# Graph layers on one core: attention kept in PSUM, and a node pass that subtracts TensorE's sum

## The chip, the cores and the metric

The kernel runs on 1 core of one Trainium2 chip. The metric is the device time of one execution in microseconds; lower is better. Engines are named as the profile names them: PE is TensorE's matmul side and PEld its weight loads, DVE is VectorE, ACT is ScalarE, POOL is GpSimd, SP is SyncE.

## The reference

A graph of 50000 nodes with 256 features and 25000 edges goes through four layers, each followed by a layer normalisation: attention with queries and keys, a hypergraph convolution, attention in the style of GAT, and a graph convolution with a batch norm. The two places that the change touches are these:

```python
def _prelu(x, a): return jnp.where(x >= 0, x, a * x)
# hypergraph layer, end:
h = _hconv(h, W2, b2, src, dst, n) + x
return _prelu(h, a)
# third layer:
Wh = (x @ W.T).reshape(n, H, C)
e = leaky_relu(e_src + e_dst, negative_slope=0.2)
e_exp = jnp.exp(e - e_max[dst])
alpha = e_exp / (denom[dst] + 1e-16)
agg = segment_sum(alpha[:, :, None] * Wh[src], dst)
return elu(agg.reshape(n, H * C))
# around both:
x = _layernorm(x + layer(x, ...))
```

## The kernel before

The program is a row of stages with a barrier between them: sorting the edges, an attention pass (`dot_pass`), a node pass, four `sum_pass` stages of the hypergraph layer, its node pass (`node_pass` with kind "hyper", called node1), the GAT attention (`gat_pass`, called gat2), one more `sum_pass`, and two last passes over the nodes.

**node1** walks over 65 groups of 768 rows (six tiles of 128 x 256) and a rest of 80 rows. In each group SP loads the rows `x` and their indices, ACT fills `g_in` with a default row (`fill`, L1475), and POOL replaces the rows that have an edge sum by six indirect DMAs (L1501). PE forms 2x + g in PSUM by two matmuls for each pair of tiles (`double_group`, L1550 and L1551), alternating between two sets of three banks, `turn_ps` and `y_ps`. DVE adds g and x in SBUF over all six tiles at once (`add`, L1663). ACT takes the negative part of that (`bend`, L1585), and DVE joins it with the banks (`join`, L1672): res = half * (1 - a) + (2x + g). Then come statistics, roots and reciprocals for two layer normalisations in a row (L1683, L1695, L1606, L1689, L1701 for the first; L1707, L1712, L1589, L1718 for the second), the first one applied by ACT (`norm_rows`, L1612), the second by DVE (`norm_again`, L1726), and two stores. Each engine runs its own list of steps; a number such as (-1, `norm_rows`) says that in step g it treats group g-1. Four slots of `x`, `g_in` and `res` go round. A slot of `x` and `g_in` is free when `ready` says that `join` is done with the group; `ready` is counted once for a group.

**gat2** walks over 49 chunks of 512 edges, sorted by target, with all steps written out (no loop). POOL fetches source and target rows (eight indirect DMAs, L1829) and nine steps later scatters a finished chunk (four, L1845); a fetch waits until PE has turned the chunk three before. PE turns the rows (L1887), ACT copies them to SBUF (L1948, L1952), PE forms scores (L1905) and values (L1912), ACT copies the values out of PSUM (`copy_values`, L1962). DVE's step is: `exponents` of chunk c-1 (L2007 to L2019, with a running maximum by a scan, L2012), `denominators` of c-2 (scan L2026), `invert`, `numerators` of c-2 (for each half a product `part`, L2044, and a scan into `acc`, L2047), `divide` of c-3 after PE has turned `acc` back (L1931, L2056), `raise_rows` of c-4 (L2065), `lower_rows` of c-4 (L2071), statistics, and reciprocals of c-5. ACT gives the exponentials through SP's DMA round trip (`spread_heads`, L1868 and L1872), the negative part and exponential of ELU (`elu_part`, L1973 and L1975) and the normalised rows (L1984).

All order between engines is by semaphores written by hand. The orders that the change rewrites are the lists at the end of each engine's block.

## Time and profile before

| what | value |
|---|---|
| median of 3 runs | 6087.7 us (6080.07 to 6090.04) |
| the profiled execution | 6102.3 us, span 6100.6 us |
| node1 in it | about 3236 to 3862 us |
| gat2 in it | about 3860 to 4772 us |
| DVE, POOL, PE busy over the span | 77%, 60%, 77% |
| mean granted TensorE clock | 0.88 |

A row of the windows gives, for a stretch, its length, the busy time of PE, PEld, DVE, ACT and POOL with the number of their instructions, then the granted TensorE clock, the DMA engines' busy share and their rate. A row of the groups has the line, engine and operation, what is written from what, the shape, the count, and behind the bar the busy time and the mean duration. A row of the timeline has the start, the duration (for merged rows of the whole lot, "x3"), the engine and the line; in brackets stands how long the engine sat idle before it and what released it. "issue" is idle time in which the engine waited for nothing that the profile shows. Durations of neighbouring DVE instructions overlap a little: the next one starts before the recorded end of the last, unless it waits for its result.

### The profile page before, as it was taken

The page shows a single profiled execution, that of the slowest core. Times are in us where ns is not written, and L with a number is a line of the kernel's source. Part 1 is how long each engine was busy: PE and PEld are TensorE (multiplying, and loading weights), DVE is VectorE, ACT ScalarE, POOL GpSimd, SP SyncE. Part 2 cuts the span into 40 slices and gives each one's busy share as a digit, 9 for nine tenths or more (in the row PEclk, how much of TensorE's full clock was granted, in tenths as well). Part 3 has the DMA queues.
Part 4 walks back from the last instruction along what each step waited for, and adds up shares of the span by engine and source line. Part 5 has one row for each costly group of instructions (what it writes and reads, how often), then busy time and mean ns, then how long its engine had stood idle before and what let it go on. Part 6 is the DMA issues. An engine that isn't in the chain of part 4 may idle for free. (4 is left out here: it accounts for less than half of the span.)

```text
span 6100.6 us, 87937 instructions
## 1 busy us (share of the span) xinstructions
PE 4685.5 (77%) x20762; PEld 3056.5 (50%) x20762; DVE 4689.8 (77%) x11129; ACT 2884.3 (47%) x5658; POOL 3632.0 (60%) x3345
## 2 busy tenths in 40 slices
PE   7899969999799887658656777676766488998665
PEld 2455434444388776547553222233333476676555
DVE  8999947666567644974577999687787578998998
ACT  0588823333267622223104777466666333333777
POOL 0477757777700076767676777688777676775000
PEclk9999979999899999679877888788888799999777
DMA  7222245555499876767676878555555476776998
GB/s 310 70 47 48 46 128 156 152 152 151 131 335 364 312 212 195 227 194 227 196 226 222 298 298 298 178 145 135 140 145 141 142 227 207 230 227 216 330 336 297
DMA packets 608830, 1234.41 MB, mean 202 GB/s; under 512 B 178196, under 2 KB 400294, under 8 KB 608708
## 3 DMA queue, kind: packets, MB, share of 16 engines
q1 hardware_dynamic: 263284, 480.55, 27.8%
q10 hardware_dynamic: 191856, 439.37, 18.7%
q0 software_dynamic: 153568, 313.14, 18.1%
q8 instruction: 43, 0.70, 0.0%
q14 instruction: 79, 0.65, 0.0%
HBM read 813.28 MB, written 492.25 MB: 214 GB/s over the span
## 5 line engine op out<-in xcount | busy, mean ns | idle before, releaser
L1501 POOL DMA_INDIRECT node_g<-sums,node_idx x782 | 882.8, 1129 | 279.2 <-issue 230.9
L918 DVE TENSOR_TENSOR_SCAN hyp_acc<-hyp_keep,hyp_acc,hyp_turn 128x512 f32<-128x512 bf16 x392 | 479.9, 1266 | 379.5 <-PE hyp_turn L874 379.5
L855 POOL DMA_INDIRECT hyp_rows<-sums,hyp_meta x588 | 591.2, 1005 | 246.8 <-issue 161.8
L855 POOL DMA_INDIRECT hyp_rows<-nodes,hyp_meta x196 | 197.2, 1006 | 521.0 <-DMA hyp_keep<-keep_dst 464.6
L874 PE MATMUL hyp_turn<-ident,hyp_rows 128*128 128x128 f32 x1568 | 281.6, 338 | 282.7 <-DMA hyp_rows<-sums,hyp_meta 222.8
L1612 ACT ACTIVATE node_res<-node_res,node_shift,node_rstd 128x256 f32<-128x256 f32 (+1 forms) x782 | 397.7, 587 | 70.2 <-DVE node_shift L1701 70.2
L874 PEld LDWEIGHTS hyp_turn<-ident,hyp_rows 128*128 128x128 f32 x1568 | 227.9, 174 | 342.7 <-DMA hyp_rows<-sums,hyp_meta 224.8
L887 PE MATMUL hyp_row<-w_W,hyp_acc 128*128 128x256 f32 x1568 | 362.9, 386 | 0.0
L594 POOL DMA_INDIRECT records_dst<-rec,rank x196 | 192.7, 983 | 283.2 <-ACT rank L524 230.8
L1533 PE MATMUL node_y<-w_Ws,node_x_T 128*128 128x256 f32 x1564 | 349.6, 380 | 0.3 <-DVE node_res L1659 0.3
L1533 PE MATMUL node_y<-wT_W_root,node_x_T 128*128 128x256 f32 x1564 | 349.2, 380 | 0.0
L994 ACT ACTIVATE hyp_res<-hyp_row,hyp_meta 128x256 f32<-128x256 f32 x392 | 164.3, 470 | 390.1 <-PE hyp_row L887 390.1
L1829 POOL DMA_INDIRECT gat_src_rows<-nodes,gat_meta x196 | 261.4, 1334 | 92.6 <-issue 58.3
L887 PEld LDWEIGHTS hyp_row<-w_W,hyp_acc 128*128 128x128 f32 x1568 | 296.8, 194 | 38.1
L1533 PEld LDWEIGHTS node_y<-w_Ws,node_x_T 128*128 128x128 f32 x1564 | 292.7, 191 | 38.0 <-DVE node_res L1659 0.7
L1533 PEld LDWEIGHTS node_y<-wT_W_root,node_x_T 128*128 128x128 f32 x1564 | 292.4, 190 | 38.1 <-DVE node_res L1659 0.9
L1659 DVE TENSOR_TENSOR node_res<-node_y,node_g 128x512 f32<-128x512 f32 x392 | 251.3, 682 | 47.2 <-PE node_y L1533 27.1
L2172 PE MATMUL final_turn<-ident,final_y 128*128 128x128 f32 (+1 forms) x782 | 159.5, 373 | 166.2 <-ACT final_z_T L2264 145.2
L1083 POOL DMA_INDIRECT att_src_rows<-in_x_dram,att_meta x196 | 239.4, 1221 | 63.1 <-issue 58.6
L1829 POOL DMA_INDIRECT gat_dst_rows<-nodes,gat_meta x196 | 230.4, 1175 | 59.7 <-issue 59.1
L1683 DVE BATCH_NORM_STATS2 node_stats<-node_res 128x6 f32<-128x256 f32 (+1 forms) x782 | 265.6, 408 | 0.1
L1601 ACT ACTIVATE node_half<-node_res 128x1536 f32<-128x1536 f32 x66 | 96.9, 1468 | 355.2 <-DVE node_res L1659 355.2
(416 smaller groups left out, 13540.1 us busy)
## 6 DMA issues: line engine op xcount, KB each, us to landing
sums<-hyp_res ACTq DMA_DIRECT2D x196, 512.0 KB
nodes<-node_res ACTq DMA_DIRECT2D x130, 768.0 KB
node_x<-nodes SPq DMA_DIRECT2D x130, 768.0 KB
att_spread<-expo SPq DMA_DIRECT2D x392, 128.0 KB
gat_spread<-expo SPq DMA_DIRECT2D x196, 256.0 KB, 5.1
delta<-fill_rows ACTq DMA_DIRECT2D x65, 768.0 KB
node_x<-in_x_dram SPq DMA_DIRECT2D x65, 768.0 KB
node_g<-delta SPq DMA_DIRECT2D x65, 768.0 KB
```

Source lines behind the costliest of these rows:

```text
L594: pool.indirect_dma_start(out=k.records[f], out_offset=bass.IndirectOffsetOnAxis(ap=rank[u][:, n:n + 1], axis=0), in_=rec[u][:, n, :], in_ ...
L855: pool.indirect_dma_start(out=rows[u][:, t, :], out_offset=None, in_=table, in_offset=bass.IndirectOffsetOnAxis(ap=meta[u][:, IDX + t:IDX ...
L874: ins = pe.transpose(turn_ps[u % WB][:, h, t * P:(t + 1) * P], rows[u][:, t, h * P:(h + 1) * P], k.ident[:])
L887: ins = pe.matmul(row_ps[u % WB][:, t, :], acc[u][:, h, at], matrix[:, h, :], start=(h == 0), stop=(h == H - 1))
L918: dve.tensor_tensor_scan(acc[u][:, h, :], keep[u][:], turn_ps[u % WB][:, h, :], acc[(u - 1) % SL][:, h, CH - 1:CH], ALU.mult, ALU.add).the ...
L1083: pool.indirect_dma_start(out=rows[:, t, :], out_offset=None, in_=table, in_offset=bass.IndirectOffsetOnAxis(ap=at[:, column + t:column + ...
L1501: pool.indirect_dma_start(out=g_in[u][0:parts, j, :], out_offset=None, in_=sums, in_offset=bass.IndirectOffsetOnAxis(ap=idx[u][0:parts, j: ...
L1533: ins = pe.matmul(y_ps[n][0:parts, j % 2, :], x_T[u % 2][:, n, j % 2, h * P:h * P + parts], matrix[:, h, :], start=(h == 0), stop=(h == H ...
L1612: ins = act.activation(res[u][0:parts, j, :], res[u][0:parts, j, :], ACT.Identity, bias=shift[u][0:parts, j:j + 1], scale=rstd[u][0:parts, ...
L1659: dve.tensor_tensor(res[u][0:parts, 2 * n:2 * n + w, :], y_ps[n][0:parts, 0:w, :], g_in[u][0:parts, 2 * n:2 * n + w, :], ALU.add).then_inc ...
L1683: ins = dve.bn_stats(stats[0:parts, j, :], res[u][0:parts, j, :])
L1829: pool.indirect_dma_start(out=rows[:, t, :], out_offset=None, in_=table, in_offset=bass.IndirectOffsetOnAxis(ap=at[:, column + t:column + ...
```

## The change

In **node1** DVE no longer adds g and x in SBUF. `add` now computes x - (2x + g) = -(x + g) with PE's sum read from PSUM, pair by pair, behind a wait for each bank; `bend` drops its factor of -1. `add` moves from the front of DVE's step to its end, and so does `bend` on ACT. `join` gives each pair of banks back by itself, and PE waits for them one by one. `fill` now waits for PE's use of `g_in`, SP's load for `added`. The second normalisation's scale comes from a second square root of the same variance (two roots on ACT, one reciprocal of 128 x 2 x 6 elements, one product `ratios`) in place of a product, a product, a root and a reciprocal.

In **gat2** the leaky maximum is written over the scores in PSUM and read there by the scan and the subtraction. The values are not copied by ACT: `part` is the bank of the values itself, multiplied in place, and the scan reads it there. `divide` works in place in the banks of the turned sums, `raise_rows` reads them in two halves and moves one step ahead (c-3), and ACT's negative part, now `elu_low`, reads the banks behind it; the exponential stays a step later (`elu_exp`). So PE's next `project` waits for the scan (`ran`), its next scores for `gapped`, its next `turn_back` for `lowered`. PE's two projections move to the end of its step, and so do `elu_low` and `norm_rows` on ACT.

```diff
-        std, rstd, shift = sb("std", [P, G]), sb("rstd", [P, G]), sb("shift", [P, G])
-        if hyper:
+        shift = sb("shift", [P, G])
+        if not hyper:
+            std, rstd = sb("std", [P, G]), sb("rstd", [P, G])
+        else:
             two_ident, bend_by = sb1("two_ident", [P, P]), sb1("bend_by", [P, 1])
-            twice, rsq, var2, std2, rstd2 = (sb("twice", [P, G, C]), sb("rsq", [P, G]), sb("var2", [P, G]),
-                                             sb("std2", [P, G]), sb("rstd2", [P, G]))
+            twice, ratio, eps_squared = sb("twice", [P, G, C]), sb("ratio", [P, G]), sb1("eps_squared", [P, 1])
+            stds, rstds = sb("stds", [P, 2, G]), sb("rstds", [P, 2, G])
+            std, rstd = [t[:, 0, :] for t in stds], [t[:, 0, :] for t in rstds]
...
-        ready = T("ready", 1, lead=SL)
+        ready = T("ready", PAIRS, lead=SL)
...
-        def rows_used(g):
-
-            return (ready.sem, ready.at(g)) if hyper else (added.sem, added.at(g))
...
-            engine.wait_ge(*rows_used(g - SL))
+            if hyper:
+                engine.wait_ge(mapped.sem, mapped.at(g - SL))
+            else:
+                engine.wait_ge(added.sem, added.at(g - SL))
...
-                    sp.wait_ge(*rows_used(g - SL))
+                    sp.wait_ge(added.sem, added.at(g - SL))
...
-                    pe.wait_ge(ready.sem, ready.at(g - 2))
...
                         to = both_ps[u % 2][n][0:parts, 0:w, :]
+                        pe.wait_ge(ready.sem, ready.at(g - 2, n + 1))
                         pe.matmul(to, two_ident[0:parts, 0:parts], x[u][at], start=True, stop=False)
                         pe.matmul(to, k.ident[0:parts, 0:parts], g_in[u][at], start=False, stop=True).then_inc(mapped.sem, 1)
...
-                    act.activation(half[u % 2][at], res[u][at], ACT.Relu, scale=-1.0).then_inc(bent.sem, 1)
-
-                def root_again(g, u, turn, parts, tiles):
-                    act.wait_ge(var2_ok.sem, var2_ok.at(g))
-                    act.activation(std2[u][0:parts, 0:tiles], var2[u][0:parts, 0:tiles], ACT.Sqrt,
-                                   bias=k.eps[0:parts, :]).then_inc(rooted2.sem, 1)
+                    act.activation(half[u % 2][at], res[u][at], ACT.Relu).then_inc(bent.sem, 1)
...
+                    if hyper:
+                        act.activation(stds[u][0:parts, 1, 0:tiles], mean_var[u][0:parts, 0:tiles, 1], ACT.Sqrt,
+                                       bias=eps_squared[0:parts, :], scale=1.0 + EPS)
                     act.activation(std[u][0:parts, 0:tiles], mean_var[u][0:parts, 0:tiles, 1], ACT.Sqrt,
...
-                    pipeline(act, SL, (AHEAD, partial(fill, engine=act)), (1, bend), (-1, norm_rows), (0, root),
-                             (-1, root_again), (-2, store_again))
+                    pipeline(act, SL, (AHEAD, partial(fill, engine=act)), (-1, norm_rows), (0, root), (1, bend),
+                             (-2, store_again))
...
+                    if hyper:
+                        dve.wait_ge(loaded[u].sem, loaded[u].at(turn))
+                    elif dense is None:
...
-                        dve.wait_ge(loaded[u].sem, loaded[u].at(turn))
-                        dve.tensor_tensor(res[u][at], g_in[u][at], x[u][at], ALU.add).then_inc(added.sem, PAIRS)
+                        for n in range(npairs(tiles)):
+                            w = len(pair_tiles(n, tiles))
+                            dve.wait_ge(mapped.sem, mapped.at(g, n + 1))
+                            ins = dve.tensor_tensor(res[u][0:parts, 2 * n:2 * n + w, :], x[u][0:parts, 2 * n:2 * n + w, :],
+                                                    both_ps[u % 2][n][0:parts, 0:w, :], ALU.subtract)
+                        ins.then_inc(added.sem, PAIRS)
...
-                    ins.then_inc(ready.sem, 1)
+                        ins.then_inc(ready.sem, 1 if n + 1 < npairs(tiles) else PAIRS - n)
...
-                    dve.reciprocal(rstd[u][at], std[u][at]).then_inc(inverted.sem, 1)
+                    if hyper:
+                        both = (slice(0, parts), slice(0, 2), slice(0, tiles))
+                        dve.reciprocal(rstds[u][both], stds[u][both]).then_inc(inverted.sem, 1)
...
-                def rstd_squared(g, u, turn, parts, tiles):
-                    at = (slice(0, parts), slice(0, tiles))
+                def ratios(g, u, turn, parts, tiles):
+
                     dve.wait_ge(inverted.sem, inverted.at(g, 1))
-                    dve.tensor_tensor(rsq[u][at], rstd[u][at], rstd[u][at], ALU.mult).then_inc(rsquared.sem, 1)
-
-                def variance_again(g, u, turn, parts, tiles):
-                    at = (slice(0, parts), slice(0, tiles))
-                    dve.wait_ge(rsquared.sem, rsquared.at(g))
-                    dve.tensor_tensor(var2[u][at], mean_var[u][0:parts, 0:tiles, 1], rsq[u][at], ALU.mult
-                                      ).then_inc(var2_ok.sem, 1)
-
-                def reciprocals_again(g, u, turn, parts, tiles):
-                    at = (slice(0, parts), slice(0, tiles))
-                    dve.wait_ge(rooted2.sem, rooted2.at(g))
-                    dve.reciprocal(rstd2[u][at], std2[u][at]).then_inc(inverted2.sem, 1)
+                    dve.tensor_tensor(ratio[u][0:parts, 0:tiles], std[u][0:parts, 0:tiles], rstds[u][0:parts, 1, 0:tiles],
+                                      ALU.mult).then_inc(related.sem, 1)
 
...
-                    dve.wait_ge(inverted2.sem, inverted2.at(g))
+                    dve.wait_ge(related.sem, related.at(g))
...
-                    pipeline(dve, SL, (-1, reciprocals), (1, add), (-1, shifts), (-1, rstd_squared), (0, join),
-                             (-1, variance_again), (-2, reciprocals_again), (0, statistics), (-2, norm_again),
-                             (0, aggregate))
+                    pipeline(dve, SL, (-1, reciprocals), (-1, shifts), (-1, ratios), (-2, norm_again), (0, join),
+                             (0, statistics), (0, aggregate), (1, add))
...
-        value = sb("value", [P, H, CH], slots=NEAR)
-        score, slight = sb("score", [heads, CH], slots=NEAR), sb("slight", [heads, CH], slots=NEAR)
+        slight = sb("slight", [heads, CH], slots=NEAR)
...
-        part, acc = sb1("part", [P, H, CH]), sb("acc", [P, H, CH], slots=NEAR)
+        acc = sb("acc", [P, H, CH], slots=NEAR)
         inv = sb("inv", [P, TPC, heads], slots=NEAR)
-        res, low = sb("res", [P, TPC, C], slots=NEAR), sb("low", [P, TPC, C], slots=NEAR)
+        low = sb("low", [P, TPC, C], slots=NEAR)
...
-        raised, fused = T("raised"), T("fused")
+        raised, fused = T("raised", 2), T("fused")
...
-                    pe.wait_ge(leaky.sem, leaky.at(c - 1))
+                    pe.wait_ge(gapped.sem, gapped.at(c - 1))
...
-                    pe.wait_ge(proj_out.sem, proj_out.at(c - 1, half + 1))
+                    pe.wait_ge(ran.sem, ran.at(c - 1, half + 1))
...
-                    pe.wait_ge(parted.sem, parted.at(c))
                     pe.wait_ge(ran.sem, ran.at(c))
-                    pe.wait_ge(divided.sem, divided.at(c - 1))
+                    pe.wait_ge(lowered.sem, lowered.at(c - 1))
...
-                written_out(SL, (0, turn_src), (-1, partial(project, half=0)), (0, turn_dst), (-1, partial(project, half=1)),
-                            (-3, turn_back), (-2, turn_denominators), (0, front_scores))
+                written_out(SL, (0, turn_src), (0, turn_dst), (-3, turn_back), (-2, turn_denominators), (0, front_scores),
+                            (-1, partial(project, half=0)), (-1, partial(project, half=1)))
...
-                def copy_values(c, u, turn, h):
-                    act.wait_ge(parted.sem, parted.at(c - NEAR))
-                    act.wait_ge(projected.sem, projected.at(c, h + 1))
-                    act.copy(value[u % NEAR][:, h, :], proj_ps[h][:]).then_inc(proj_out.sem, 1)
-
...
-                def elu_part(c, u, turn):
-                    act.wait_ge(divided.sem, divided.at(c))
+                def elu_low(c, u, turn):
                     act.wait_ge(fused.sem, fused.at(c - NEAR))
-                    act.activation(low[u % NEAR][:], res[u % NEAR][:], ACT.Relu, scale=-1.0).then_inc(lowered.sem, 1)
+                    for n in range(2):
+                        act.wait_ge(raised.sem, raised.at(c, n + 1))
+                        ins = act.activation(low[u % NEAR][:, 2 * n:2 * n + 2, :].rearrange("p t f -> p (t f)"), back_ps[n][:],
+                                             ACT.Relu, scale=-1.0)
+                    ins.then_inc(lowered.sem, 1)
+
+                def elu_exp(c, u, turn):
                     act.wait_ge(lowered.sem, lowered.at(c))
                     act.activation(low[u % NEAR][:], low[u % NEAR][:], ACT.Exp, scale=-1.0).then_inc(elu_e.sem, 1)
...
-                written_out(SL, (0, copy_src), (-1, partial(copy_values, h=0)), (0, copy_dst), (-1, partial(copy_values, h=1)),
-                            (-5, root), (-1, exponentials), (-4, elu_part), (0, fifth), (-6, norm_rows))
+                written_out(SL, (0, copy_src), (0, copy_dst), (-5, root), (-1, exponentials), (-4, elu_exp), (0, fifth),
+                            (-3, elu_low), (-6, norm_rows))
...
-                    dve.tensor_tensor(score[now][:], slight[now][:], score_ps[0:heads, :], ALU.max).then_inc(leaky.sem, 1)
+                    dve.tensor_tensor(score_ps[0:heads, :], slight[now][:], score_ps[0:heads, :], ALU.max
+                                      ).then_inc(leaky.sem, 1)
...
-                    dve.tensor_tensor_scan(top_m[now][:, 1:CH + 1], score[now][:], reset[u % FAR][:], top_m[before][:, CH:CH + 1],
+                    dve.tensor_tensor_scan(top_m[now][:, 1:CH + 1], score_ps[0:heads, :], reset[u % FAR][:], top_m[before][:, CH:CH + 1],
...
-                    dve.tensor_tensor(shifted[:], score[now][:], top_m[now][:, 0:CH], ALU.subtract).then_inc(gapped.sem, 1)
+                    dve.tensor_tensor(shifted[:], score_ps[0:heads, :], top_m[now][:, 0:CH], ALU.subtract).then_inc(gapped.sem, 1)
...
-                        dve.wait_ge(proj_out.sem, proj_out.at(c))
...
-                    dve.tensor_tensor(part[:, h, :], spread[now][:, h, 1, :], value[now][:, h, :], ALU.mult
+                    dve.wait_ge(projected.sem, projected.at(c, h + 1))
+                    dve.tensor_tensor(proj_ps[h][:], spread[now][:, h, 1, :], proj_ps[h][:], ALU.mult
                                       ).then_inc(parted.sem, 1)
                     dve.wait_ge(parted.sem, parted.at(c, h + 1))
-                    dve.tensor_tensor_scan(acc[now][:, h, :], spread[now][:, h, 0, :], part[:, h, :], acc[before][:, h, CH - 1:CH],
+                    dve.tensor_tensor_scan(acc[now][:, h, :], spread[now][:, h, 0, :], proj_ps[h][:], acc[before][:, h, CH - 1:CH],
                                            ALU.mult, ALU.add).then_inc(ran.sem, 1)
...
-                    dve.wait_ge(elu_e.sem, elu_e.at(c - NEAR))
                     for n in range(2):
                         dve.wait_ge(back.sem, back.at(c, n + 1))
                         at = slice(2 * n, 2 * n + 2)
                         dve.tensor_tensor(
-                            res[u % NEAR][:, at, :].rearrange("p t (n c) -> p (t n) c", n=heads),
+                            back_ps[n][:].rearrange("p (m c) -> p m c", c=CPH),
                             back_ps[n][:].rearrange("p (m c) -> p m c", c=CPH),
                             inv[u % NEAR][:, at, :].rearrange("p t n -> p (t n)").unsqueeze(2)
                             .to_broadcast([P, 2 * heads, CPH]), ALU.mult).then_inc(divided.sem, 1)
...
-                    dve.wait_ge(divided.sem, divided.at(c))
                     dve.wait_ge(turned.sem, turned.at(c))
-                    dve.scalar_tensor_tensor(dst_rows[u][:], res[u % NEAR][:], 0.0, dst_rows[u][:], ALU.max, ALU.add
-                                             ).then_inc(raised.sem, 1)
+                    for n in range(2):
+                        rows = dst_rows[u][:, 2 * n:2 * n + 2, :].rearrange("p t f -> p (t f)")
+                        dve.wait_ge(divided.sem, divided.at(c, n + 1))
+                        dve.scalar_tensor_tensor(rows, back_ps[n][:], 0.0, rows, ALU.max, ALU.add).then_inc(raised.sem, 1)
...
                 written_out(SL, (-1, exponents), (-2, denominators), (-3, invert), (-2, partial(numerators, h=0)),
-                            (-2, partial(numerators, h=1)), (-3, divide), (-4, raise_rows), (-4, lower_rows),
+                            (-2, partial(numerators, h=1)), (-3, divide), (-3, raise_rows), (-4, lower_rows),
                             (-4, statistics), (-4, aggregate), (-5, reciprocals), (-5, shifts))
```

## Rows read from the trace of the kernel before

**Rows 1.** Page, part 1: each engine's busy us, share, instructions.
```profile
PE 4685.5 (77%) x20762; PEld 3056.5 (50%) x20762; DVE 4689.8 (77%) x11129; ACT 2884.3 (47%) x5658; POOL 3632.0 (60%) x3345
```

**Rows 2.** Windows: node1; all of gat2; gat2 early; gat2 steady.
```profile
3300.00:3800.00 500.00, 356.41 (x671) 142.82 (x670) 463.52 (x1504) 354.09 (x557) 397.94 (x336) 0.88 0.80 299
3860.00:4772.00 912.00, 598.95 (x2156) 290.92 (x2156) 705.86 (x1326) 558.03 (x735) 706.81 (x588) 0.82 0.51 137
3945.00:4032.00 87.00, 66.35 (x263) 29.92 (x262) 83.99 (x161) 65.09 (x85) 70.54 (x55) 0.93 0.58 152
4100.00:4680.00 580.00, 393.01 (x1404) 194.90 (x1403) 458.95 (x864) 361.94 (x479) 463.26 (x384) 0.83 0.52 141
```

**Rows 3.** Timeline of one group's step in node1.
```profile
3529.59 0.19 DVE L1689 RECIPROCAL node_rstd<-node_std 128x6 f32<-128x6 f32 x1 [0.37 <-ACT node_std L1606]
...
3530.07 1.76 DVE L1663 TENSOR_TENSOR node_res<-node_g,node_x 128x1536 f32<-128x1536 f32 x1 [0.29 <-DMA node_g<-sums,node_idx]
...
3530.59 2.13 POOL L1501 DMA_INDIRECT node_g<-sums,node_idx  x1 [0.30 <-issue]
...
3531.90 2.06 DVE L1672 SCALAR_TENSOR_TENSOR node_res<-node_half,node_bend_by,node_y 128x512 f32<-128x512 f32 x3
...
3533.02 1.00 POOL L1501 DMA_INDIRECT node_g<-sums,node_idx  x1 [0.30 <-issue]
...
3539.07 1.76 DVE L1663 TENSOR_TENSOR node_res<-node_g,node_x 128x1536 f32<-128x1536 f32 x1 [0.30 <-DMA node_g<-sums,node_idx]
```

**Rows 4.** Line L1501, 3236 to 3862: ns min/median/max, first and last start.
```profile
L1501 POOL DMA_INDIRECT node_g<-sums,node_idx x391: 965/1006/2587, 3248.1 to 3830.2; - x196
```

**Rows 5.** Groups by line in the sum passes, 2130 to 3236.
```profile
L855 POOL DMA_INDIRECT hyp_rows<-sums,hyp_meta x588 | 591.2, 1005 | 246.8 <-issue 161.8 <-DMA hyp_keep<-keep_src 52.2 <-DMA hyp_keep<-keep_dst 27.7
L918 DVE TENSOR_TENSOR_SCAN hyp_acc<-hyp_keep,hyp_acc,hyp_turn 128x512 f32<-128x512 bf16 x392 | 479.9, 1266 | 379.5 <-PE hyp_turn L874 379.5
```

**Rows 6.** Timeline of DVE in the first node pass.
```profile
1849.60 1.29 DVE L1659 TENSOR_TENSOR node_res<-node_y,node_g 128x512 f32<-128x512 f32 x2
...
1853.98 0.51 DVE L1695 BATCH_NORM_AGGREGATE node_mean_var<-node_stats 128x2 f32<-128x6 f32 x6 [0.15 <-DVE node_stats L1683]
```

**Rows 7.** Line L927, written to PSUM and to SBUF: ns min/median/max.
```profile
L927 DVE SCALAR_TENSOR_TENSOR hyp_row<-hyp_row,hyp_meta,row_b x196: 480/484/494, 2428.3 to 2683.6; 128x256 f32<-128x256 f32 x196
L927 DVE SCALAR_TENSOR_TENSOR hyp_res<-hyp_row,hyp_meta,row_b x196: 455/473/477, 2988.7 to 3237.8; 128x256 f32<-128x256 f32 x196
```

**Rows 8.** Timelines of gat2: first and fortieth chunk's scatter; one long issue.
```profile
3982.55 1.03 POOL L1845 DMA_INDIRECT nodes<-gat_dst_rows,gat_meta  x1 [0.30 <-issue]
...
4308.13 1.28 DVE L2047 TENSOR_TENSOR_SCAN gat_acc<-gat_spread,gat_acc,gat_part 128x512 f32<-128x512 f32 x1
...
4308.45 1.78 POOL L1829 DMA_INDIRECT gat_src_rows<-nodes,gat_meta  x1 [0.30 <-issue]
...
4694.78 1.03 POOL L1845 DMA_INDIRECT nodes<-gat_dst_rows,gat_meta  x1 [0.30 <-issue]
```

**Rows 9.** Groups by line and shape in gat2.
```profile
L2047 DVE TENSOR_TENSOR_SCAN gat_acc<-gat_spread,gat_acc,gat_part 128x512 f32<-128x512 f32 x98 | 126.5, 1290 | 3.4
...
L2044 DVE TENSOR_TENSOR gat_part<-gat_spread,gat_value 128x512 f32<-128x512 f32 x98 | 66.6, 680 | 5.5 <-issue 4.1 <-DMA gat_spread<-expo 1.3
...
L2026 DVE TENSOR_TENSOR_SCAN gat_den<-gat_expo,gat_den 4x512 f32<-4x512 f32 x49 | 62.0, 1266 | 0.0
L2012 DVE TENSOR_TENSOR_SCAN gat_max<-gat_score,gat_max,gat_reset 4x512 f32<-4x512 f32 x49 | 62.0, 1266 | 0.0
L2071 DVE SCALAR_TENSOR_TENSOR gat_dst_rows<-gat_low,gat_dst_rows 128x1024 f32<-128x1024 f32 x49 | 60.5, 1235 | 106.7 <-ACT gat_low L1975 106.1
```

**Rows 10.** Timelines of PE in gat2: eight turns twice, a projection.
```profile
3871.07 1.97 PE L1887 MATMUL gat_turn<-ident,gat_src_rows 128*128 128x128 f32 x8 [30.33 <-DMA gat_src_rows<-nodes,gat_meta]
...
4312.05 1.09 PE L1887 MATMUL gat_turn<-ident,gat_src_rows 128*128 128x128 f32 x8 [0.81 <-DMA gat_src_rows<-nodes,gat_meta]
...
4312.98 1.88 PE L1912 MATMUL gat_proj<-gat_src_T,wT_W 128*128 128x512 f32 x4
```

12 lines of the change are left out of this document (7 added, 5 removed).

## The prediction

> **What bounds the kernel now.** The page comes first: DVE and PE are busy for 77% of the span, POOL for 60% [rows 1]. Such shares mix stages with different limits, and the change touches two stages alone, so each is read by itself, first by its windows, then by waits and timeline.
>
> In node1 the stretch from 3300 to 3800 holds 336 POOL instructions, busy 397.94 us [rows 2]. Each has 0.30 us of issue in front of it [rows 3], so POOL's queue fills 397.94 + 336 x 0.30 = 498.7 of 500 us: POOL is the bound. DVE is busy 463.52 us and waits in each step a little for a root (0.37) and for a gather that POOL issued (0.29) [rows 2, 3]. A group's step lasts from 3530.07 to 3539.07, 9.00 us [rows 3]. In it five issues take 1.01 + 0.30 = 1.31 us, the sixth 2.13 + 0.30 = 2.43; the sum is 8.98. The long one starts at 3530.59, inside DVE's addition of two SBUF tiles (3530.07 to 3531.83), and ends 0.89 us after it [rows 3]. The median issue is 1.006 us [rows 4], the mean in this stretch 397.94/336 = 1.184 [rows 2]: 336 x 0.178 = 60 us, or 1.07 for each of its 56 groups, of such delay. An issue beside `join` (from 3531.90, one operand in PSUM), at 3533.02, takes 1.00 [rows 3].
>
> In gat2 the same reckoning for 4100 to 4680 gives 463.26 + 384 x 0.30 = 578.5 of 580 us: POOL again [rows 2]. Its mean issue is 463.26/384 = 1.206 us against some 1.0. From the first chunk's scatter (3982.55) to the fortieth's (4694.78) pass 39 steps in 712.2 us, 18.26 each [rows 8]. A long issue looks as before: a DVE scan with two SBUF inputs runs from 4308.13 to 4309.41, the issue that starts at 4308.45 takes 1.78 and ends 0.82 after the scan [rows 8]. The counter-test is the sum passes: 588 issues beside scans of 1266 ns, of which one input lies in PSUM (`hyp_turn`), have a mean of 1005 [rows 5]. So what costs POOL time is a DVE instruction with two SBUF inputs under way when an issue starts. What DVE could do if POOL did not bind is seen early in gat2, where POOL has no scatters yet: 83.99 busy of 87 us; its 161 instructions there, at 27 a chunk (1326 in 49), are 5.95 chunks, so a step is 14.6 us [rows 2].
>
> **node1, part by part.** POOL: the only long DVE instruction with two SBUF inputs goes, so six issues cost 6 x 1.31 = 7.86 us instead of 8.98. DVE then is next. Its list without waits is 9.00 - 0.37 (root) - 0.30 (gather) = 8.33 us [rows 3]. Edits, start to start:
> - `add` now takes 1.68 us for 1536 columns (3530.07 to the next instruction). After: three instructions with PSUM in. Two of the first node pass's take 1.29 with a last one of 0.68, so 0.61 each, 1.8 in all [rows 6]; by `join`'s pace, three in 2.06, it would be 1.97 [rows 3]. I take the same operation's: +0.13, bound +0.30.
> - out go two products and a reciprocal, 0.08 + 0.08 + 0.10 start to start, in comes a product: -0.18. The reciprocal's six more elements: nothing to 0.03.
> - instructions that stood apart now wait for their neighbour's result: aggregation right behind statistics (0.15 us idle in the first node pass [rows 6], and the overlap of 0.08 lost), statistics behind `join` and `norm_again` behind `ratios` (0.1 each), shifts behind the reciprocal (0.03): +0.45, bounds 0 and 0.6.
> - the root's wait goes, since `add` now lies over both roots (0.3 + 0.28 us on ACT against 1.8).
>
> Sum 8.33 + 0.13 - 0.18 + 0.45 = 8.7 us, against 9.0: 65 x 0.28 = 18 us less. The bounds are 8.2 and 9.0. The page "Perfetto Trace Analysis" of the Trainium skill, section Optimizing Scalar/DVE Operations, gives DVE an access overhead of about 60 ns on SBUF and 125 ns on PSUM; by it the three additions are `join`'s 1.97, the step 8.9 and the gain 7 us. The row of the same operation is nearer, so I stay with 0.61.
>
> What is queued behind the new waits: `add` waits for PE's bank (`mapped`), and behind it stand the next step's reciprocals. PE does a group ahead, since its banks come free in `join` of the step before, some 6 us before the additions start; its work is 6 pairs of 1.02 at full clock, started 0.86 apart. `bend` (1.48 on ACT) starts at the end of `add`, and 2.3 us of reciprocals and `norm_again` lie before the `join` that needs it. ACT's `fill` moves behind `bend` and the store's issue; POOL gets a slot some 20 us before its group is added and needs 7.9 + landing + PE. At the start PE's first group at half clock delays the first `add` by about 6 us; the shorter drain (no second root's round) gives about that back. I count 18 - 2 = 16.
>
> **gat2, part by part.** POOL: two-SBUF-input work in a chunk is now the maximum's scan 1.27, its subtraction 0.68, the denominators' scan 1.27, two products of 0.68, two scans of 1.29, `raise_rows` (same form and size as `lower_rows`) and `lower_rows` 1.24 each [rows 9]: 9.7 us. Afterwards the denominators and `lower_rows` alone, 2.5 us. An issue ends about 0.85 after such an instruction instead of 1.01 after its own start, so it loses the rest of it less 0.17. With issues starting every 1.31 us, an instruction of length D costs (D - 0.17)^2 / (2 x 1.31): 0.46 for 1.27, 0.10 for 0.68, 0.48 for 1.29, 0.44 for 1.24. The sum now is 0.46 + 0.10 + 0.46 + 0.20 + 0.96 + 0.88 = 3.06; measured are 18.26 - 12 x 1.30 = 2.66, so the model is scaled by 0.87. Afterwards (0.46 + 0.44) x 0.87 = 0.8. POOL's step becomes 15.6 + 0.8 = 16.4 instead of 18.26: 39 x 1.86 = 72 us less. If the two fall into step with the issues, the cost is 0 at best and (1.27 - 0.17) + (1.24 - 0.17) = 2.2 at worst: steps of 15.6 to 17.8, gains of 104 to 18.
>
> DVE stays under it: products and divisions written to PSUM cost 484 against 473 ns in a like pair of rows [rows 7]; `raise_rows` in two halves costs 2 x 0.66 for 1.25. Four such writes and the halves are +0.1: 14.6 becomes 14.7. ACT loses two copies of 0.57 us a chunk and the table loads stay as they are.
>
> New waits: PE's `project` stands behind the scores and waits for `ran`; behind it are the next `turn_src` and `turn_dst`, for which `turn_back` and so DVE's `divide` wait. From the end of the second scan: one projection 1.88, two turns, a copy of 1.0 between them, `turn_back`: 1.9 + 3 x 1.09 + 1.0 = 6.2 us at full clock, and at half clock (1.97 a turn, the projection doubled) 10.7 [rows 10]. DVE wants it one step, 16.4 us, later. ACT's `elu_low` waits for `raise_rows`; behind it are `norm_rows` (2.1) and the next copy, which ends some 6.4 us after the scan: also in time. What is late next is POOL itself still. The drain, from the fortieth scatter at 4694.78 to the stage's end at 4772, is mostly DVE's and ACT's own work: I count 0.
>
> **Sum.** 72 + 16 = 88 us of the profiled execution's 6102.3, giving 6014. That execution lies 14.6 us above the median of the three runs, so I take 6087.7 - 88 = 6000.
>
> **The rivals.** (a) The engines lock together in gat2: DVE, PE and ACT wait for each other through the banks that now serve as work space (one `proj_ps` a half from projection to scan, `back_ps` from turn to `elu_low`). For: PE's clock is down in part of every step (0.83 mean) [rows 2]. Against: at 14.6 us a step PE, with mean clock 0.93, already kept up [rows 2]. At 17.3 us the gain is 39 x 0.96 = 37, with 8 in node1: 6043. Chance 0.15.
> (b) The long issues have another cause than the operands, and come back elsewhere. For: one in six is a pattern that a full ring could give as well. Against: the unhindered issues beside PSUM operands [rows 5] and the scan's case [rows 8]. Time 6088. Chance 0.06. The page "SBUF — State Buffer" of the Trainium skill, section Who interferes with whom, speaks for this rival: it says that a DVE instruction with two SBUF inputs collides only with GpSimd instructions that read SBUF, and infers that descriptor generation needs the write side. The 1.76 us addition and the 2.13 us issue beside it [rows 3] speak against that inference.
> (c) The blocks fall luckily: gat2 at 15.7 (100 us), node1 at 8.5 (32): 5956. Chance 0.12.
> (d) Slower: PE becomes the bound because its clock stays at 1.2 GHz. In both stages PE is now in the path that DVE waits on. A chunk's PE work is about 10.6 us at full clock, 21.2 at half (as 1.09 to 1.97 for a turn [rows 10]); it passes 18.26 once the mean granted clock is under 0.58, and at 0.5 costs 49 x 2.9 = 142 us: 6230. Now it is 0.83 and 0.88 [rows 2]. Chance 0.07.
>
> **How the numbers follow.** The forecast has 0.60. Low end: 104 + 20 less, 5964; high end: 18 + 12 less, 6058. That takes in (a) and most of (c); I widen it to 5960 to 6060. Faster by over 0.2% (12 us, about what a measurement of this kernel can tell from no change): forecast, (a) but for a little, (c): 0.86. Within 0.2%: (b) and the rest of (a), 0.07. Slower: 0.07.
>
> **What would show it.** In node1 the issues' maximum falls from 2.6 us to about 1.1, POOL gets idle time behind `fill`, DVE is busy over 97% of a stretch, a step is 8.7. In gat2 the mean issue falls from 1.206 to about 1.07, with long ones only beside L2026 and `lower_rows`; POOL still waits for nobody; the step is 16.4. Wrong would be: long issues that stay beside instructions with PSUM inputs; DVE waits on `gat_proj` or `gat_back` of more than 1 us a chunk; a granted clock well below 0.8.

## The result and the profile after

The changed kernel takes 5988.8 us (median; 5983.9 to 5991.8) against 6088.9 for the kernel before: ratio 0.9833, 95% interval 0.9821 to 0.9846, so 100 us less. Forecast were 6000 and a range of 5960 to 6060. The profiled execution took 5983.93, with a span of 5982.1.

Where the time went, by stage. A stage is counted from its first instruction on a tile of its own to the next stage's first; "step" in gat2 is the 39 steps from the first chunk's scatter to the fortieth's, divided; the last row ends with the last counted instruction.

| us, profiled executions | before | after | difference |
|---|---|---|---|
| up to node1 | 3242.4 | 3234.6 | -7.8 |
| node1 | 620.6 | 600.8 | -19.8 |
| gat2 | 918.3 | 828.3 | -90.0 |
| of it, start to first scatter | 119.6 | 109.5 | -10.1 |
| of it, 39 steps | 712.2 | 636.6 | -75.6 |
| of it, the rest (drain) | 86.5 | 82.2 | -4.3 |
| behind gat2 | 1316.5 | 1315.5 | -1.0 |

The first and the last row are unchanged code and differ by 8.8 us: that is how far two executions stand apart. It is half of the 18 us by which the difference of the two profiles, 118, exceeds that of the medians, 100. The stages vary too: the old attention took 912.5 us in `e1` and 920.5 in `e3` below, the old node pass 617.7 in `e2`, and the changed kernel profiled once more (`after_again`) had 824.2 us in gat2. So a stage length of one profile is good to some 4 us.

First, page part 1 and the windows of node1 and of gat2 (columns as in [rows 2]), which answer to [rows 1, 2]:

```profile
PE 4661.5 (78%) x20762; PEld 3053.5 (51%) x20762; DVE 4691.2 (78%) x11177; ACT 2829.8 (47%) x5609; POOL 3472.0 (58%) x3345
...
3300.00:3800.00 500.00, 368.44 (x696) 148.01 (x696) 486.39 (x1552) 361.98 (x575) 347.64 (x345) 0.88 0.86 306
...
4000.00:4600.00 600.00, 442.26 (x1682) 226.25 (x1680) 546.02 (x1075) 397.13 (x536) 465.22 (x441) 0.90 0.58 158
```

The page's first line could not have told where 100 us went: POOL's busy time fell by 160 us, DVE's not at all. In node1 POOL now fills 347.64 + 345 x 0.30 = 451 of 500 us, and DVE is busy for 97.3%: the bound has passed from POOL to DVE. In gat2 POOL still fills 465.22 + 441 x 0.30 = 597.5 of 600, with a mean issue of 1.055 us instead of 1.206; it remains the bound.

Over the 39 steps the account closes. They hold 468 issues, 0.305 us apart, and POOL is never idle beyond that: 143 us of gaps before and after, and in every run below but e5. Call delay what an issue takes above 1.01 us: it sums to 99.1 us before and 23.7 after, 75.4 of the 75.6 us that the steps gained. The 80 issues ahead of the first scatter carry 13.3 us before and 3.3 after, 10.0 of the 10.1 that the start gained.

A group's step in node1, timelines of DVE and of POOL, against [rows 3]; below them POOL's line against [rows 4] (ns min/median/max; first and last start) and what it waited for from 3228 to 3840:

```profile
3524.93 1.85 DVE L1668 TENSOR_TENSOR node_res<-node_x,node_y 128x512 f32<-128x512 f32 x3
...
3528.83 2.05 DVE L1679 SCALAR_TENSOR_TENSOR node_res<-node_half,node_bend_by,node_y 128x512 f32<-128x512 f32 x3
3530.91 2.06 DVE L1690 BATCH_NORM_STATS2 node_stats<-node_res 128x6 f32<-128x256 f32 x6
3533.12 0.55 DVE L1706 BATCH_NORM_AGGREGATE node_mean_var<-node_stats 128x2 f32<-128x6 f32 x6 [0.16 <-DVE node_stats L1690]
3533.72 1.88 DVE L1668 TENSOR_TENSOR node_res<-node_x,node_turn 128x512 f32<-128x512 f32 x3
3535.52 0.22 DVE L1698 RECIPROCAL node_rstds<-node_stds 128x12 f32<-128x12 f32 x1
...
3559.77 0.65 DVE L1668 TENSOR_TENSOR node_res<-node_x,node_y 128x512 f32<-128x512 f32 x1
...
3534.39 1.01 POOL L1503 DMA_INDIRECT node_g<-sums,node_idx  x1 [0.30 <-issue]
...
3539.30 1.00 POOL L1503 DMA_INDIRECT node_g<-sums,node_idx  x1 [1.28 <-ACT node_g L1477]
...
L1503 POOL DMA_INDIRECT node_g<-sums,node_idx x391: 970/1006/1141, 3240.0 to 3800.0; - x196
...
  ACT node_g L1477: 64.2, 57
```

The subtraction is now three instructions with an input in PSUM. The issue that starts inside them, at 3534.39, takes 1.01 us, where its like took 2.13; no issue of the stage is over 1.14. POOL has idle time once a group (1.28 us behind `fill`). The 391 issues span 560.0 us instead of 582.1. The three subtractions take 1.80 to the start of the reciprocal, and aggregation waits 0.16 us for the statistics.

In gat2: scatters of the first and the fortieth chunk and one DVE scan with the issue beside it, against [rows 8]; then DVE's waits from 4000 to 4600 (us in total, times, longest):

```profile
3944.91 1.03 POOL L1844 DMA_INDIRECT nodes<-gat_dst_rows,gat_meta  x1 [0.30 <-issue]
...
4211.75 1.28 DVE L2046 TENSOR_TENSOR_SCAN gat_acc<-gat_spread,gat_acc,gat_proj 128x512 f32<-128x512 f32 x1
...
4211.88 1.01 POOL L1828 DMA_INDIRECT gat_dst_rows<-nodes,gat_meta  x1 [0.30 <-issue]
...
4581.52 1.03 POOL L1844 DMA_INDIRECT nodes<-gat_dst_rows,gat_meta  x1 [0.30 <-issue]
...
DVE gat_dst_rows L2070 <- ACT gat_low L1973: 31.3, 20, 2.1
DVE gat_proj L2043 <- DMA gat_spread<-expo: 4.9, 8, 1.3
```

The same scan of 1.28 us, now with one input in PSUM, no longer lengthens the issue that starts 0.13 us into it. DVE does not wait for PE at `gat_proj` or `gat_back`; the 4.9 us at `gat_proj` are for the spread exponents.

### The profile page after: what moved, and what is told of

It reads as the page before. It is cut to its first block and busy times, and to the rows that moved or that the text cites. A ratio compares the mean times of both kernels' runs of the same rounds, so it can differ in the third digit from the quotient of the medians.

```text
span 5982.1 us, 87960 instructions
## 1 busy us (share of the span) xinstructions
PE 4661.5 (78%) x20762; PEld 3053.5 (51%) x20762; DVE 4691.2 (78%) x11177; ACT 2829.8 (47%) x5609; POOL 3472.0 (58%) x3345
## 3 DMA queue, kind: packets, MB, share of 16 engines
q0 software_dynamic: 153568, 313.14, 18.9%
## 5 line engine op out<-in xcount | busy, mean ns | idle before, releaser
L1503 POOL DMA_INDIRECT node_g<-sums,node_idx x782 | 812.2, 1039 | 328.0 <-issue 215.4
L855 POOL DMA_INDIRECT hyp_rows<-sums,hyp_meta x588 | 591.2, 1005 | 247.5 <-issue 167.0
L855 POOL DMA_INDIRECT hyp_rows<-nodes,hyp_meta x196 | 197.2, 1006 | 522.5 <-DMA hyp_keep<-keep_dst 465.8
L1828 POOL DMA_INDIRECT gat_src_rows<-nodes,gat_meta x196 | 203.2, 1037 | 95.3 <-issue 58.6
L1100 POOL DMA_INDIRECT delta<-att_res,att_put x196 | 211.6, 1080 | 73.1 <-issue 57.9
L1844 POOL DMA_INDIRECT nodes<-gat_dst_rows,gat_meta x196 | 204.6, 1044 | 76.5 <-issue 57.6
```

Of the source, the lines that this page charges most:

```text
L855: pool.indirect_dma_start(out=rows[u][:, t, :], out_offset=None, in_=table, in_offset=bass.IndirectOffsetOnAxis(ap=meta[u][:, IDX + t:IDX ...
L1100: pool.indirect_dma_start(out=out, out_offset=bass.IndirectOffsetOnAxis(ap=put[u][:, t:t + 1], axis=0), in_=res[u][:, t, :], in_offset=Non ...
L1503: pool.indirect_dma_start(out=g_in[u][0:parts, j, :], out_offset=None, in_=sums, in_offset=bass.IndirectOffsetOnAxis(ap=idx[u][0:parts, j: ...
L1828: pool.indirect_dma_start(out=rows[:, t, :], out_offset=None, in_=table, in_offset=bass.IndirectOffsetOnAxis(ap=at[:, column + t:column + ...
L1844: pool.indirect_dma_start(out=out, out_offset=bass.IndirectOffsetOnAxis(ap=meta[u][:, PUT + t:PUT + t + 1], axis=0), in_=dst_rows[u][:, t, ...
```

## The experiments

"Delay" below is put to the DVE instruction under way when the issue started; an issue of over 1.06 us is called held. In gat2 the sums are over the 39 steps, where not said otherwise, and are worked out from the traces; the expectations count from 3990 to 4640, which gives slightly other numbers (11.8 and 8.6 us for `lower_rows` and the denominators' scan in the changed kernel, 10.3 and 9.3 over the 39 steps). Each whole time is a median beside runs of the kernel before on the same chip, and the ratio is to those.

| run | us | ratio (95%) | node1 | gat2 | gat2 step |
|---|---|---|---|---|---|
| changed kernel | 5988.8 | 0.9833 (0.9821 to 0.9846) | 600.8 | 828.3 | 16.32 |
| after_again | 5987.9 | 0.9827 (0.9814 to 0.9841) | 601.3 | 824.2 | 16.22 |
| e1_node_only | 6076.9 | 0.9976 (0.9966 to 0.9985) | 598.8 | 912.5 | 18.14 |
| e2_gat_only | 6003.3 | 0.9856 (0.9841 to 0.9871) | 617.7 | 828.4 | 16.32 |
| e3_add_in_three | 6075.8 | 0.9976 (0.9965 to 0.9987) | 604.1 | 920.5 | 18.28 |
| e4_product_in_sbuf | 6052.6 | 0.9943 (0.9929 to 0.9956) | 600.1 | 892.8 | 17.70 |
| e10_rows_in_sbuf | 5994.8 | 0.9836 (0.9821 to 0.9851) | 600.6 | 835.8 | 16.52 |
| e5_project_early | 6283.9 | 1.0313 (1.0292 to 1.0333) | 599.6 | 1124.7 | 21.90 |
| e6_lower_in_halves | 5981.2 | 0.9816 (0.9801 to 0.9832) | 599.6 | 828.1 | 16.29 |
| e7_norm_split | 5983.8 | 0.9818 (0.9802 to 0.9835) | 591.3 | 824.6 | 16.19 |
| e9_all_in_halves | 5978.5 | 0.9812 (0.9797 to 0.9827) | 588.9 | 827.4 | 16.32 |
| e11_lower_in_psum | 5974.2 | 0.9804 (0.9789 to 0.9819) | 600.8 | 816.0 | 15.98 |
| e12_psum_and_split | 5965.8 | 0.9792 (0.9773 to 0.9811) | 590.0 | 818.0 | 16.04 |

**Each half alone.** The kernel before with one of the two functions taken from the changed kernel.

> The kernel before with the change's node pass alone; the attention is the old one. My theory (the node pass and the attention gain each by itself, and the node pass gains what its step loses): 16 to 20 us off, so about 6070, with a step of the node pass of 8.7 us. Rival (the node pass gains nothing and the whole 100 us come from the attention): within 3 us of before. Rival (part of the gain in the attention hangs on the node pass ahead of it, through the state in which the attention starts): more than 25 us off here, or the two halves don't add up to 100.

> The kernel before with the change's attention pass alone; the node pass is the old one. My theory: 75 to 90 us off, so about 6005, with a step of the attention of 16.3 us, and together with the node pass alone the whole 100 us within 3 us. Rival (the halves help each other): the two sum to less than 90. The start of the attention came 10 us sooner in the changed kernel, which I had counted at nothing: if that is the attention's own, the stretch from its start to its first scatter is about 110 us here too; if it came from the faster node pass before it, it is about 119.

Measured: 0.24% of 6090 is 15 us for the node pass (13 by medians; the interval is 9 to 21), 1.44% is 88 us for the attention; together 102, the whole change. No sign that the halves lean on each other. gat2's start took 119.5 us in e1 and 109.2 in e2: the 10 us that I had counted at nothing belong to the attention's own change. For node1 15 us are a little under the 16 to 20; its stage was 21.8 shorter in the profile, its step 8.70 (mean of 64).

**Length of one instruction, with no PSUM in it.** On the kernel before:

```diff
-                        dve.tensor_tensor(res[u][at], g_in[u][at], x[u][at], ALU.add).then_inc(added.sem, PAIRS)
+                        for n in range(npairs(tiles)):
+                            w = len(pair_tiles(n, tiles))
+                            ins = dve.tensor_tensor(res[u][0:parts, 2 * n:2 * n + w, :], g_in[u][0:parts, 2 * n:2 * n + w, :],
+                                                    x[u][0:parts, 2 * n:2 * n + w, :], ALU.add)
+                        ins.then_inc(added.sem, PAIRS)
```

> The kernel before, with the node pass's one add over 1280 elements a row (two inputs in SBUF, 1.3 us) written as three adds (512, 512 and 256 elements) with the same inputs, so that VectorE does the same work and a little more overhead, and no PSUM is read by it. My theory (a row gather or row add issued on GpSimd beside a VectorE instruction with two inputs in SBUF ends about 0.85 us after that instruction does, so a shorter one costs less): issues of about 2.1 us beside the add are gone, none is over 1.6 us there, GpSimd needs less than VectorE, and the step falls from 9.0 to about 8.8 us: 8 to 15 us off the whole. Rival (it is the sum of bytes read from SBUF that blocks GpSimd, not the length of one instruction): the delay per group stays near 1.1 us, the step stays at 9.0, and the time is within 4 us of before, or a little slower for the overhead of two more instructions. Rival (the gain of the node pass came from VectorE having less to do): also no gain here, since VectorE has about 0.15 us a group more to do.

(A row of the add has 1536 elements and it takes 1.76 us [rows 3]; the 1280 and 1.3 in that text are a slip.) Measured: 14 us off, as much as the whole change of the node pass, with DVE given slightly more to do. The window of node1, two issues and their DVE instructions:

```profile
3300.00:3800.00 500.00, 366.47 (x688) 147.30 (x687) 475.47 (x1663) 363.56 (x572) 373.26 (x345) 0.87 0.83 306
...
3406.57 1.90 DVE L1665 TENSOR_TENSOR node_res<-node_g,node_x 128x512 f32<-128x512 f32 x3
...
3407.41 1.33 POOL L1501 DMA_INDIRECT node_g<-sums,node_idx  x1 [0.30 <-issue]
...
3404.02 1.65 DVE L1730 TENSOR_SCALAR node_twice<-node_res,node_rstd 128x256 f32<-128x256 f32 x6
...
3404.39 1.40 POOL L1501 DMA_INDIRECT node_g<-sums,node_idx  x1 [0.30 <-issue]
```

Mean issue 373.26/345 = 1.082 instead of 1.184; the longest of the stage is 1.66 instead of 2.59. The issue of 3407.41 starts in the second third of the add and ends at 3408.74; it is held by one third only, not by all three. The 391 issues span 3240.3 to 3802.7, 562.4 us, against 582.1 before and 560.0 after. So what counted in node1 is how long one instruction holds, and the subtraction from TensorE's sum is one way among others to shorten it: the mean step is 8.74 us, in the changed kernel 8.73, before 9.00. POOL's queue fills 373.26 + 345 x 0.30 = 476.8 of the 500 us here, so POOL is no longer the bound; DVE, busy for 95%, waits 19.8 us of the 500 for a root. The rivals fall: bytes are as before, and DVE's load is a little more. What my account lacked are the issues beside `node_twice`, an instruction with one SBUF input: 17.3 of the 26.8 us of delay that stay from 3300 to 3800.

**One SBUF input put back in gat2.** On the changed kernel:

```diff
-                    dve.tensor_tensor(proj_ps[h][:], spread[now][:, h, 1, :], proj_ps[h][:], ALU.mult
+                    dve.tensor_tensor(part[:, h, :], spread[now][:, h, 1, :], proj_ps[h][:], ALU.mult
...
-                    dve.tensor_tensor_scan(acc[now][:, h, :], spread[now][:, h, 0, :], proj_ps[h][:], acc[before][:, h, CH - 1:CH],
+                    dve.tensor_tensor_scan(acc[now][:, h, :], spread[now][:, h, 0, :], part[:, h, :], acc[before][:, h, CH - 1:CH],
```

> The changed kernel, with one thing put back in the attention: the products of the spread exponents and the projected rows go to SBUF instead of back into their PSUM bank, and the scan over them reads both its inputs from SBUF. VectorE's time for the two is nearly the same (scan 1.24 instead of 1.27 us). My theory (two inputs in SBUF on VectorE hold back GpSimd's issues): GpSimd's mean issue in the attention rises by about 0.07 us, its step from 16.3 to about 17.1 us, and the whole is 25 to 40 us slower than the changed kernel, so about 6020. Rival (what the change gained in the attention is ScalarE's and VectorE's saved work, 1.3 and 1.0 us a chunk, and the banks): no change, within 5 us.

Measured: 64 us slower, 64.5 of the 90 us of gat2 (start 120.2 us, as before the change; step 17.70). Window, and two DVE and two POOL rows:

```profile
4000.00:4600.00 600.00, 423.17 (x1493) 226.25 (x1491) 494.36 (x962) 351.59 (x476) 475.93 (x408) 0.82 0.54 145
...
4212.31 1.28 DVE L2046 TENSOR_TENSOR_SCAN gat_acc<-gat_spread,gat_acc,gat_part 128x512 f32<-128x512 f32 x1
...
4214.21 1.28 DVE L2046 TENSOR_TENSOR_SCAN gat_acc<-gat_spread,gat_acc,gat_part 128x512 f32<-128x512 f32 x1
...
4212.72 1.74 POOL L1828 DMA_INDIRECT gat_src_rows<-nodes,gat_meta  x1 [0.30 <-issue]
4214.77 1.55 POOL L1828 DMA_INDIRECT gat_src_rows<-nodes,gat_meta  x1 [0.31 <-issue]
```

Both issues end 0.83 to 0.87 us after the scan under way when they started (4213.59 and 4215.49). The scans' duration is what it was; only POOL's mean issue went from 1.055 to 1.166. ScalarE's copies stayed removed, so its saved work is not what the change lives on. Why the price is twice the forecast: beside the scans lie 39.7 us of delay (69 of 80 issues that start in one are held, 0.6 us each), near what I expected, but the delay beside the unchanged `lower_rows` rose from 10.3 to 24.3 us (35 of 38 held instead of 17 of 29), and gat2's start lost 10.7 us. All delay together rose by 53.3 us, the 39 steps by 53.8. A hold moves the issues behind it, and where they land is no matter of even chance.

**The rows in SBUF.** On the changed kernel, `divide` writes `res` in SBUF, and `raise_rows` and `elu_low` read it there in the same halves:

```diff
-                            back_ps[n][:].rearrange("p (m c) -> p m c", c=CPH),
+                            res[u % NEAR][:, at, :].rearrange("p t (n c) -> p (t n) c", n=heads),
...
-                        dve.scalar_tensor_tensor(rows, back_ps[n][:], 0.0, rows, ALU.max, ALU.add).then_inc(raised.sem, 1)
+                        dve.scalar_tensor_tensor(rows, res[u % NEAR][:, at, :], 0.0, rows, ALU.max, ALU.add).then_inc(raised.sem, 1)
```

> The changed kernel, with the other half of the attention's change put back: the divided rows go from their PSUM banks to SBUF, and ScalarE and the adding of the positive part read them there (still two instructions of 512 elements, so that VectorE's time stays and only the place of one input differs). With the product in SBUF alone, 64 of the attention's 90 us had come back, more than the 25 to 40 I had expected, because the later steps of GpSimd then also met other VectorE instructions (the lowering by one over 1024 elements: 34 of 38 issues slow instead of 19 of 40). My theory: GpSimd's issues beside these two instructions are held, at most 0.5 us each, 0.2 to 0.5 us a chunk, and the whole is 10 to 30 us slower than the changed kernel: 6000 to 6020. Rival (holding back the banks until ScalarE has read them, or ScalarE's reading PSUM, has a price or a gain of its own): outside of 0 to 35 us, or with no slow issues beside the line.

Measured: 6 us over the changed kernel by medians, a ratio that can't be told from it, and 7.5 us in gat2: under the 10 to 30. The holds are there (27 of 40 issues that start in `raise_rows` are held), but 6 us in all, since most start in its last 0.2 us and lose only 0.05. Product and rows put back singly cost 64 + 7.5 of 90 us; the rest (the scores' scan and subtraction, `raise_rows` in one piece of 1.24, ScalarE's two copies) was not undone by itself. In the kernel before 21.1 of the 99.1 us of delay lie beside `raise_rows` and 5.8 beside the maximum's scan, in the changed kernel 0.2 and 0.2.

**The order of TensorE's work.** On the changed kernel:

```diff
-                written_out(SL, (0, turn_src), (0, turn_dst), (-3, turn_back), (-2, turn_denominators), (0, front_scores),
-                            (-1, partial(project, half=0)), (-1, partial(project, half=1)))
+                written_out(SL, (0, turn_src), (-1, partial(project, half=0)), (0, turn_dst), (-1, partial(project, half=1)),
+                            (-3, turn_back), (-2, turn_denominators), (0, front_scores))
```

> The changed kernel with TensorE's two projections of the attention back at their old places in its written order, between and before the row transposes, where they now wait for VectorE's scan of the chunk before. My theory (the new order is needed by the change, since a bank is now held until the scan has read it): TensorE waits at the projection for the scan, so the transposes and the front scores behind it come late, VectorE waits for them, and the attention's step grows from 16.3 to 18 us or more: 70 us or more on the changed kernel, which is as slow as the kernel before or slower. Rival (TensorE has slack enough, and the order is a matter of taste): within 10 us of the changed kernel.

Measured: 295 us on the changed kernel (296 in gat2), four times my lower bound. Windows, then waits from 4000 to 4800 (us in total, times, longest), and a piece of timeline:

```profile
4000.00:4600.00 600.00, 351.15 (x1230) 168.66 (x1231) 395.40 (x764) 283.91 (x386) 369.13 (x331) 0.76 0.43 116
...
ACT gat_dst_T L1950 <- PE gat_turn L1886: 403.9, 37, 12.2
PEld gat_proj L1911 <- DVE gat_acc L2046: 351.3, 37, 10.3
PE gat_proj L1911 <- DVE gat_acc L2046: 342.5, 37, 10.1
POOL gat_src_rows L1828 <- issue: 221.5, 148, 6.3
DVE gat_back L2054 <- PE gat_back L1929: 205.1, 37, 6.3
...
4305.36 3.50 PE L1911 MATMUL gat_proj<-gat_src_T,wT_W 128*128 128x512 f32 x4 [9.14 <-DVE gat_acc L2046]
```

DVE is busy for 66% of the stretch, PE for 59%, and POOL with its gaps fills 78%: PE waits 9.3 us a step for the scan, then DVE 5.5 us for PE, whose transposes stand behind the waiting projection. The projection after the wait takes 3.50 us instead of 1.88; the granted clock of the stretch is 0.76. This is rival (a) as it would have looked, and the reordering in the change is a part that it can't do without.

**Shorter holds, and fewer.** Four variants of the changed kernel. `e7` splits the second scaling, 4 tiles ahead of `join` and 2 between the statistics and the aggregation:

```diff
-                    pipeline(dve, SL, (-1, reciprocals), (-1, shifts), (-1, ratios), (-2, norm_again), (0, join),
-                             (0, statistics), (0, aggregate), (1, add))
+                    pipeline(dve, SL, (-1, reciprocals), (-1, shifts), (-1, ratios), (-2, partial(norm_again, n=0)), (0, join),
+                             (0, statistics), (-2, partial(norm_again, n=1)), (0, aggregate), (1, add))
```

> The changed kernel, where in the node pass the second scaling (six instructions of 0.34 us) is put in two places of VectorE's order: four before the joining, two between the statistics and their aggregation, which in the changed kernel follow each other at once and wait 0.16 us a group. My theory (VectorE is now the bound of the node pass at 97% busy, so each idle stretch of it that goes shortens the step): up to 0.2 us of 8.7 a group over 67 groups, so 5 to 14 us off, and the wait of the aggregation for the statistics is gone. Rival (GpSimd or the row gathers are still near enough to be the bound): the wait goes and VectorE idles elsewhere, within 4 us of the changed kernel.

Measured: node1 9.5 us shorter, as the theory has it; the whole is 0.9818, 5 to 9 us under the changed kernel's two ratios, within its interval. DVE's longest wait from 3300 to 3800 in the changed kernel, which is not among the waits of `e7`; then `e7`'s window and POOL's line:

```profile
DVE node_mean_var L1706 <- DVE node_stats L1690: 8.2, 52, 0.2
...
3300.00:3800.00 500.00, 371.23 (x711) 148.69 (x710) 490.65 (x1576) 367.04 (x585) 348.31 (x346) 0.89 0.89 309
...
L1503 POOL DMA_INDIRECT node_g<-sums,node_idx x391: 966/1007/1142, 3240.7 to 3791.6; - x196
```

DVE is at 98.1% and the 391 issues span 550.9 instead of 560.0 us. That DVE bounds node1 after the change is shown by this: DVE's list loses a wait of 0.16 us a group, and the mean step falls from 8.73 to 8.58.

`e6` writes `lower_rows` as two instructions of 512 elements, `e9` adds to it the denominators' scan in two halves (the second from the first's last column) and `e7`'s split.

```diff
-                    dve.scalar_tensor_tensor(dst_rows[u][:], low[u % NEAR][:], -1.0, dst_rows[u][:], ALU.add, ALU.add
+                    for n in range(2):
+                        at = slice(2 * n, 2 * n + 2)
+                        ins = dve.scalar_tensor_tensor(dst_rows[u][:, at, :], low[u % NEAR][:, at, :], -1.0,
```

> The changed kernel with the attention's lowering by one (two inputs in SBUF, 1024 elements a row, 1.22 us) written as two instructions of 512. My theory (an issue is held until about 0.85 us after a VectorE instruction with two SBUF inputs ends, so the longer instruction costs more than two short ones, also at the price of 0.1 us more on VectorE, which isn't the bound): the late half of the attention, where 12 of 13 such issues were slow and the step was 16.8, comes near the early half's 15.95: 5 to 15 us off, so about 5979. Rival (the step late in the stage is set by the wait of VectorE for ScalarE's exponential, 31 us in 600, and not by the issues): within 4 us of the changed kernel.

> The changed kernel with three splits: the node pass's second scaling in two places (alone, this took 9 us off the node pass), and in the attention both remaining long instructions with two SBUF inputs in two halves each, the lowering by one and the scan of the denominators. The lowering in halves alone cut its own delays from 11.8 to 5.5 us in 650, but the scan's grew from 8.6 to 11.7 and the attention took as long as before (828 us). My theory (each hold counts while GpSimd is the bound, and the halves of the scan cost a third of the whole): the attention falls by 5 to 12 us, and with the node pass the whole is 14 to 21 us under the changed kernel. Rival (the attention's step is by now set by a loop through VectorE, ScalarE and GpSimd that shorter holds don't shorten): the attention stays within 3 us of 828, and the whole gains only the node pass's 9 us.

Measured: gat2 at 828.1 and 827.4, no gain in the stage. For the whole, e6's 0.9816 is 7 to 10 us under the changed kernel's two ratios, within its interval, and no stage of its profile shows such a gain. In e9 node1 gives 12 us and the whole 9. Windows of e6 and of e9:

```profile
4360.00:4480.00 120.00, 88.69 (x325) 47.02 (x324) 106.41 (x219) 76.79 (x106) 93.48 (x88) 0.89 0.60 157
```

```profile
4360.00:4480.00 120.00, 89.12 (x329) 49.00 (x330) 107.96 (x219) 75.16 (x101) 93.17 (x89) 0.83 0.59 154
```

POOL's queue fills 93.48 + 88 x 0.30 = 119.9 of 120 us in e6 and as much in e9, so its issues are the bound still. The numbers are the rivals' forecast; a loop or a wait for the exponential as the limit, which they gave as the reason, is not what the traces show. The halves did hold less beside `lower_rows` (5.5 and 4.6 us instead of 10.3), but the denominators' scan held more (11.8, and 14.2 for its two halves, instead of 9.3), and all delay came to 22.7 and 23.6 us against 23.7. Why the issues fall so that the sum stays I don't know; e11 says that it isn't a floor.

`e11` writes ScalarE's exponential into the bank of the divided rows, and `lower_rows` reads it there behind the next chunk's exponents; `turn_back` waits for `fused` instead of `lowered`. ScalarE computes the exponential a step sooner, right behind `elu_low`, which the cut does not show:

```diff
-                    act.activation(low[u % NEAR][:], low[u % NEAR][:], ACT.Exp, scale=-1.0).then_inc(elu_e.sem, 1)
+                    for n in range(2):
+                        ins = act.activation(back_ps[n][:], low[u % NEAR][:, 2 * n:2 * n + 2, :].rearrange("p t f -> p (t f)"),
+                                             ACT.Exp, scale=-1.0)
+                    ins.then_inc(elu_e.sem, 1)
...
+                        ins = dve.scalar_tensor_tensor(rows, back_ps[n][:], -1.0, rows, ALU.add, ALU.add)
...
-                written_out(SL, (-1, exponents), (-2, denominators), (-3, invert), (-2, partial(numerators, h=0)),
+                written_out(SL, (-1, exponents), (-4, lower_rows), (-2, denominators), (-3, invert), (-2, partial(numerators, h=0)),
```

> The changed kernel once more, unaltered, on the same chip and against the same runs of the kernel before as the two variants that follow it, so that these are compared with it and not with a ratio from another chip. All theories: 0.983 of before, within 0.15%, as first measured.

> The changed kernel, taken one step further in the attention: ScalarE writes its exponential back into the PSUM bank of the divided rows, and the lowering by one reads it there, in two halves, right after the exponents of the next chunk; TensorE may fill the bank again only when that is done. Every long VectorE instruction of the attention but the scan of the denominators now has an input in PSUM. My theory: no GpSimd issue beside the lowering is slow any more, nor does VectorE wait for the exponential behind the adding of the positive part (31 us in 600), so all of the stage runs at the 15.95 us a step that its first half has, not 16.3: 10 to 18 us off the changed kernel. Rival (bound by banks: TensorE's transposes back now wait for VectorE, and VectorE for them, as in the run with the early projections, which cost 290 us): the step is over 17 us and the whole 25 us or more slower than the changed kernel.

Measured: 13.7 us under the changed kernel on the same chip, a step of 15.98. Windows of the changed kernel and then of e11:

```profile
4000.00:4480.00 480.00, 354.00 (x1365) 178.76 (x1364) 442.35 (x869) 321.51 (x434) 371.88 (x355) 0.91 0.59 159
```

```profile
4000.00:4480.00 480.00, 370.54 (x1381) 187.10 (x1380) 448.67 (x918) 331.15 (x472) 370.30 (x360) 0.89 0.60 164
```

The mean issue goes from 1.048 to 1.029 us, and none of the 39 from 3990 to 4640 that start in `lower_rows` is held. The wait for `gat_low` is gone; in its place DVE waits 21.0 us in 600 for the spread exponents' DMA. The delay over the 39 steps is 10.9 us against 23.7, the steps 13.2 us shorter. The bank that is held longer costs nothing that POOL's queue shows. The run changes several things at once (the input's place, two halves, DVE's and ScalarE's order); halves alone gained nothing in e6, and the other parts were not run singly.

`e12` joins e11 and e7:

> The two variants that gained most, in one kernel: the node pass's second scaling in two places (its pass 9 to 12 us shorter alone) and the attention's exponential back into PSUM with the lowering read from there (14 us off the changed kernel). My theory (the stages don't share a bound, so the gains add): 20 to 25 us under the changed kernel, 0.979 of before, about 5965. Rival (the gain of the one was partly a lucky start of the next stage): 12 to 16 us, as with the second alone.

Measured: 0.9792, the theory's 0.979: 22 us under the changed kernel and 124 under the one before. The gains of the two stages add up here.

## Why the prediction was right, point by point, and where it missed

**The bound.** Right in both stages. POOL with its 0.30 us of issue filled them before; gat2 is still POOL's, node1 is DVE's now, which e7 shows. The mechanism (an issue held until about 0.85 us after a long DVE instruction) was shown in both directions, by e3 without PSUM and by e4 with one input put back. Rival (b) falls with them. The counter-test read its row too widely: the 588 issues are not all beside scans. In that stretch 355 of the 784 issues of L855 start in one, and none of these takes over 1.02 us, so the test holds.

**node1.** Forecast 8.7 us a step; four steps from subtraction to subtraction (3524.93 to 3559.77) are 8.71 each, the mean of 64 is 8.73, against 9.00. The terms: three subtractions 1.80 (forecast 1.8, by the pace of the same operation; the 1.97 of `join`'s pace, which also the Trainium skill's overheads in "Perfetto Trace Analysis", Optimizing Scalar/DVE Operations, had led to, did not come), aggregation's wait 0.16 (0.15), longest issue 1.14 (1.1), DVE busy 97.3% (over 97), and POOL idle behind `fill`. The stage gave 19.8 us where I had 16. The 64 steps gave 17.0 of it; the term that missed is the two edges, for which I had taken 2 off and which gave 2.8 (from the stage's start to the first addition 18.9 us instead of 15.3, from the last one to its end 14.6 instead of 20.9).

**gat2's steady part.** Forecast 16.4 us a step, measured 16.32; 72 us, measured 75.6. POOL's mean issue 1.055 (1.07), long ones only beside the denominators' scan, `lower_rows` and, with 1.6 us, the two `gat_diff` instructions. DVE does not wait for PE at `gat_proj` or `gat_back`, the clock is 0.90. But the good sum hides that its model is coarse: with evenly spread issues the scan of the denominators should cost 0.40 us a chunk and `lower_rows` 0.38; they cost 9.3/39 = 0.24 and 10.3/39 = 0.26. And the cost is uneven in time: until 4250 the mean step is 16.0, and of 13 issues that start in `lower_rows` one is held; from 4350 on all 13 are, and it is 16.8. The expectations for e4 (25 to 40 against 64), e10 (10 to 30 against 7.5), e6 (5 to 15) and e9 (5 to 12 in the stage, both against 0 to 1) missed by the same model.

**gat2's start and drain: the step that failed.** I left the start out without a reason and put the drain at nothing, as "mostly DVE's and ACT's own work". They gave 10.1 and 4.3 us. POOL's gathers bind the first 110 us as they do the rest, and holds lengthen them there as well: 10.0 us of delay went from these 80 issues, e4, which brings only the scans' holds back, has a start of 120.2, e2 without the new node pass 109.2. A row in hand said so. I read the stretch from 3945 to 4032 as one where POOL does not bind and has no scatters yet; but its queue fills 70.54 + 55 x 0.30 = 87.0 of the 87 us, and the first scatter, at 3982.55, lies in it. So the 14.6 us a step there is not shown to be DVE's own pace. Of the drain's 4.3 us only 1.9 are delay that went; the rest is open.

**The sum.** 88 forecast. The two profiles differ by 109.8 in the two stages, 21.8 more: 14.4 are gat2's start and drain, 3.6 its 39 steps, 3.8 node1. The medians differ by 100, 12 more than forecast. The 3.6 and 3.8 are no larger than what two profiles of the same stage differ by. The 14.4 are: the old attention's start and drain took 205 to 208 us in three runs (before, e1, e3), the changed one's 192 in three (after, after_again, e2).

**The rivals.** (a) 6043 and (d) 6230 did not come. e5 shows (a)'s mechanism at the old order of the projections, with 5.6 us a step where I gave it 0.9: PE's wait for the scan and DVE's wait for PE follow one another in each step. For (d), the granted clock in gat2's steady part was 0.90 where it had been 0.83 [rows 2]: the doubt went the other way. (c), the lucky phase, came in part: gat2's first half ran at 16.0, where (c) has about 15.7 for all of it.

## What to carry to other kernels

Before costing an edit, add the gaps to the busy time of the engine that issues the gathers (here 0.30 us for each of 336 issues turned 80% busy into full), in the start of a stage as well, and see which instructions of the other engine its long issues start in. A long instruction with both inputs in SBUF was made harmless in two ways, by an input in PSUM and by shorter pieces, and the pieces cost no bank and no order. In node1 they gained as much as the whole change of the node pass (e3); in gat2 they gained nothing, as the delay moved elsewhere (e6, e9). So add up the delay of all issues, not that beside one instruction. When a bank becomes work space, the engine that refills it has to come to it after its last reader in its own order; left where it was, the projection cost 295 us, three times what the change gained.

## What was not expected of the hardware

An instruction with a single SBUF input can hold an issue too: beside `node_twice` (tensor by a scalar per row, SBUF to SBUF, six of 0.35 us, 0.26 apart) 45 of 60 issues in e3 were held, 1.40 us in the row shown; in the changed kernel 13 of 77, at most 1.14; in the kernel before none of 60. Where in the six an issue starts decides: in e3 the held ones start up to 0.4 us behind the first of the six, in the changed kernel nearly all 0.1 us behind it, and of those that start 0.9 us behind it or later, as all do in the kernel before, none is held. My step "what costs POOL time is a DVE instruction with two SBUF inputs" was too narrow there. The Trainium skill, "SBUF — State Buffer", section Who interferes with whom, counts `tensor_scalar` among the operations that can take the pair of ports shared with GpSimd, and the held issues agree. The same section infers that a two-input `tensor_tensor` leaves descriptor generation alone; e3 (same inputs, shorter pieces, longest issue 1.66 instead of 2.59) and e4 (1.74 beside a scan with both inputs in SBUF, 1.01 beside the same scan with one) speak against that inference. Each of these issues also has an index tile in SBUF as its input (`node_idx`, `gat_meta`), and no run here parts the reading of the indices from the rest of the issue, so what exactly is held stays open.

Delays don't add as independent chances. Halving one instruction's hold (e6) took 4.8 us of delay from it, and others took on 3.8; putting back two scans (e4) more than doubled the delay beside a third instruction that was not touched.
